# Dilated attention written out as 112 units, a batch's tail inside the next batch, values through DRAM

## What was changed

The projection stage computes the values too, once for each token, adds the bias, puts a block of 16 ones beside each head's 16 values and stores this in DRAM. Two value buffers are filled from there by DMA, in the order of the three branches; both stacks and both value buffers are requested inside the projection stage. The heads of the value weights are permuted so that the heads of one offset lie together. The attention is one sequence of 112 units with three score banks of one unit each and five buffers of exponentials; a unit is weighted three steps after its scores; maxima of the next batch are taken two at a step from step 8 on; the tail of a batch is distributed over fixed steps of the next one. The norm is applied by ScalarE as scale and shift (`Settled`, a class moved up unchanged).

```diff
-def split_projection(nc, k, tag, src_q, src_k, wq, wk, bias, q_dram, k_dram, stacks):
...
+HEAD_ORDER = (0, 2, 1, 3)
+
+def head_slot(h):
+    return 4 * HEAD_ORDER.index(h % 4) + h // 4
+
+class Values:
+    LOADS = 16 * 9
...
+    def load(self, sp, i):
+        ve, done = self.ve[i % 2], self.loaded[i]
+        rows = self.dram[i * SEQ:(i + 1) * SEQ, :, :]
+        sp.wait_ge(self.stored[i], 16 * TILES)
+        sp.dma_start(ve[:, 0:TILES, :, :], rows.rearrange("(j p) h d -> p j h d", p=P)).then_inc(done, 16)
+        for j in (4, 5):
+            for odd in range(2):
+                heads = slice(8 * odd, 8 * odd + 8)
+                src = rows[(j - 4) * 256:(j - 3) * 256, heads, :].rearrange("(p two) h d -> two p h d", two=2)[odd]
+                sp.dma_start(ve[:, j, heads, :], src).then_inc(done, 16)
+        for q in range(4):
+            heads = slice(head_slot(q), head_slot(q) + 4)
+            src = rows[:, heads, :].rearrange("(p four) h d -> four p h d", four=4)[q]
+            sp.dma_start(ve[:, 6, heads, :], src).then_inc(done, 16)
+
+def first_projection(nc, k, wq, wk, wv, bias, bv, q_dram, k_dram, stacks, values):
...
+        @block.tensor
+        def _(pe):
+            for i in range(B):
...
+                for t in range(TILES):
+                    tok = slice(i * SEQ + t * P, i * SEQ + (t + 1) * P)
+                    if i >= 1:
+                        pe.wait_ge(v_kept.sem, v_kept.at(i - 1, t + 1))
+                    for c in range(KD):
+                        last = pe.matmul(pv[t][:, 0:D], k["xT"][:, c, tok], wv[:, c, :], start=(c == 0), stop=(c == KD - 1))
+                    last.then_inc(v_done.sem, 1)
...
+        @block.vector
...
+                if i >= 1:
+                    dve.wait_ge(values.stored[i - 1], 16 * TILES)
+                for t in range(TILES):
+                    dve.wait_ge(v_done.sem, v_done.at(i, t + 1))
+                    dve.tensor_tensor(vx[:, t, :, 0:DH], pv[t][:, 0:D].rearrange("p (h d) -> p h d", d=DH),
+                                      bv[:, :].rearrange("p (h d) -> p h d", d=DH), ALU.add).then_inc(v_kept.sem, 1)
+        @block.sync
...
+            for i in range(B):
+                store(i)
+                if i < 2:
+                    sp.wait_ge(stored[i].sem, stored[i].at(0, 16 * 2 * NM))
+                    stacks.load(sp, i, i)
+                store_values(i)
+                if i >= 1:
+                    if i - 1 < 2:
+                        values.load(sp, i - 1)
+            for n in range(2):
+                sp.wait_ge(stored[n].sem, stored[n].at(1, 16 * 2 * NM))
+            sp.wait_ge(values.stored[B - 1], 16 * TILES)
+
+PROBS = 5
+WEIGH_LATER = 3
+SCORE_BANKS = 3
+UNITS = QUADS * BLOCKS
+MAX_FIRST, MAX_PER_STEP = 8, 2
+
+def quad_step(g, later):
+    return BLOCKS * g + BLOCKS - 1 + WEIGH_LATER + later
+
+KEEP_AT = {quad_step(g, 1): g for g in range(QUADS)}
+TURN_U_AT = {quad_step(g, 2): g for g in range(QUADS)}
...
+OUT_AT = {quad_step(3, 6): 0, quad_step(3, 8): 1}
...
+KEEP_X_AT = {quad_step(3, 14): 0, quad_step(3, 16): 1}
+MAXIMA_DONE = MAX_FIRST + UNITS // MAX_PER_STEP
+FIRST_BRANCHES_AT, KEEP_FIRST_AT, LAST_BRANCH_AT = MAXIMA_DONE, MAXIMA_DONE + 1, MAXIMA_DONE + 2
...
 def dilated_attention(nc, k, w, stacks, values, wo, bo):
...
         @block.sync
         def _(sp):
-            stacks.load(sp, 1, 1)
             sp.dma_start(k["x"][:, :, :], w["x"]).then_inc(x_loaded, 16)
             sp.dma_start(k["ctxT"][:, :, :], w["ctxT"]).then_inc(ctx_loaded, 16)
...
+            for i in range(B):
+                sp.wait_ge(m_best.sem, m_best.at(i, 2))
+                sp.dma_start(stacks.q[i % 2][MAX_ROW:ROWS, :, :], mt[:, :]).then_inc(m_row[i % 2].sem, 16)
+                if 1 <= i < B - 1:
+                    sp.wait_ge(t_done.sem, t_done.at(i - 1, UNITS))
+                    stacks.load(sp, i + 1, (i + 1) % 2)
+                    sp.wait_ge(exp_read.sem, exp_read.at(i - 1, UNITS))
+                    values.load(sp, i + 1)
...
+            for s in range(LAST_STEP + 1):
+                if s < B * UNITS:
+                    scores(s)
+                for n, (i, u) in enumerate(max_units(s)):
+                    if u == 0:
+                        stacks.wait_loaded(pe, i, i % 2)
+                    maximum(i, u)
+                if 0 <= s - WEIGH_LATER < B * UNITS:
+                    weighted(s - WEIGH_LATER)
+                for i, g in each_task(TURN_U_AT, s):
+                    turn_u(i, g)
+                for i, c in each_task(TURN_Y_AT, s):
+                    turn_y(i, c)
+                for i, two in each_task(OUT_AT, s):
+                    project(i, two)
+                for i, kk in each_task(TURN_X_AT, s):
+                    turn_x(i, kk)
+                i, u = s // UNITS + 1, s % UNITS
+                if i < B and u == FIRST_BRANCHES_AT:
+                    first_branches(i)
+                if i < B and u == LAST_BRANCH_AT:
+                    last_branch(i)
```

More of the change, by code:

```diff
@@ new lines, in _, with store, store_values @@
+        @block.sync
+        def _(sp):
+            def store(i):
+                for j in range(NM):
+                    dst = q_dram if j < KD else k_dram
+                    rows = slice((j % KD) * P, (j % KD + 1) * P)
+                    sp.wait_ge(hi_ready.sem, hi_ready.at(i, j + 1))
+                    sp.dma_start(dst[0, rows, batch_cols(i)], hi[:, i % 2, j, :]).then_inc(stored[i % 2].sem, 16)
+                    sp.wait_ge(lo_ready.sem, lo_ready.at(i, j + 1))
+                    sp.dma_start(dst[1, rows, batch_cols(i)], lo[:, i % 2, j, :]).then_inc(stored[i % 2].sem, 16)
+            def store_values(i):
+                sp.wait_ge(ones_set, TILES)
+                for t in range(TILES):
+                    sp.wait_ge(v_kept.sem, v_kept.at(i, t + 1))
+                    at = i * SEQ + t * P
+                    sp.dma_start(values.dram[at:at + P, :, :], vx[:, t, :, :]).then_inc(values.stored[i], 16)
+            for half in range(2):
+                stacks.set_edges(sp, k["edges"], half)
+            for i in range(B):
+                store(i)
[3 more added lines that the diff above has]
+                store_values(i)
+                if i >= 1:
+                    if i - 1 < 2:
[3 more added lines that the diff above has]
+            sp.wait_ge(values.stored[B - 1], 16 * TILES)
@@ new lines @@
+PROBS = 5
[7 more added lines that the diff above has]
+TURN_U_AT = {quad_step(g, 2): g for g in range(QUADS)}
+DIVIDE_AT = {quad_step(g, 3): g for g in range(QUADS)}
+TURN_Y_AT = {quad_step(1, 5): 0, quad_step(3, 4): 1}
+KEEP_Y_AT = {quad_step(1, 6): 0, quad_step(3, 5): 1}
+OUT_AT = {quad_step(3, 6): 0, quad_step(3, 8): 1}
@@ new lines, with each_task @@
+ADD_AT = {quad_step(3, 7): 0, quad_step(3, 9): 1}
+APPLY_AT = quad_step(3, 12)
+TURN_X_AT = {quad_step(3, 13): 0, quad_step(3, 15): 1}
+KEEP_X_AT = {quad_step(3, 14): 0, quad_step(3, 16): 1}
+MAXIMA_DONE = MAX_FIRST + UNITS // MAX_PER_STEP
+FIRST_BRANCHES_AT, KEEP_FIRST_AT, LAST_BRANCH_AT = MAXIMA_DONE, MAXIMA_DONE + 1, MAXIMA_DONE + 2
+LAST_STEP = (B - 1) * UNITS + max(KEEP_X_AT)
+def each_task(table, s):
+    for i in range(B):
+        if s - i * UNITS in table:
+            yield i, table[s - i * UNITS]
@@ new lines, in max_units, with dilated_attention, sb, sig @@
+def max_units(s):
+    i, u = s // UNITS + 1, s % UNITS - MAX_FIRST
+    if i >= B or u < 0 or u * MAX_PER_STEP >= UNITS:
+        return []
+    return [(i, u * MAX_PER_STEP + n) for n in range(MAX_PER_STEP)]
+def dilated_attention(nc, k, w, stacks, values, wo, bo):
+    with Stage(nc) as ctx:
+        def sb(name, shape, dt=F32):
+            return ctx.enter_context(nc.sbuf_tensor(f"a_{name}", shape, dt))
+        def sig(name, per):
+            return Signal(ctx, nc, f"a_{name}", per)
+        def ps(name):
+            return ctx.enter_context(nc.psum_tensor(f"a_{name}", [P, SEQ], F32))
+        mx = sb("mx", [P, MAX_SLOTS, H], F16)
+        mrow = sb("mrow", [H, 2, SEQ])
+        mt = sb("mt", [H, SEQ], F16)
+        probs = sb("probs", [P, PROBS, 4, P])
+        us = sb("us", [P, 2, SEQ])
+        recip = sb("recip", [P, 2, TILES, 4])
+        y = sb("y", [P, TILES, D])
+        yT = sb("yT", [P, KD, SEQ])
+        max_bank = [ps(f"max{n}") for n in range(2)]
+        score = [ps(f"score{n}") for n in range(SCORE_BANKS)]
+        u_bank = [ps(f"u{n}") for n in range(2)]
+        misc = ps("misc")
+        norm = Settled(ctx, nc, k, "a")
+        s_done, s_max = sig("s_done", UNITS), sig("s_max", UNITS)
+        m_turned, m_first, m_best = sig("m_turned", 2), sig("m_first", 1), sig("m_best", 2)
+        m_row = [sig(f"m_row{n}", 16) for n in range(2)]
+        t_done, exp_done, exp_read = sig("t_done", UNITS), sig("exp_done", UNITS), sig("exp_read", UNITS)
+        u_kept, u_turned, recip_ready, y_kept = (sig(n, QUADS) for n in ("u_kept", "u_turned", "recip_ready", "y_kept"))
+        y_turned, yT_kept = sig("y_turned", KD), sig("yT_kept", KD)
```

(219 more changed lines are left out.)

254 lines of the change are left out of this document (104 added, 150 removed).

## The computation

```python
SEGMENTS = ((128, 1), (256, 2), (512, 4))

def _branch(q, k, v, w, r):
    ...
    idx = (h % r)[:, None] + jnp.arange(eff)[None, :] * r
    pos = jnp.arange(n_seg)[None, :, None] * w + idx[:, None, :]
    hh = h[:, None, None]
    qg = q[:, hh, pos]
    kg = k[:, hh, pos]
    vg = v[:, hh, pos]
    scores = jnp.einsum('bhsid,bhsjd->bhsij', qg, kg)
    causal = jnp.tril(jnp.ones((eff, eff), bool))
    scores = jnp.where(causal, scores, jnp.finfo(scores.dtype).min)
    m = scores.max(-1, keepdims=True)
    p = jnp.exp(scores - m)
    s = p.sum(-1, keepdims=True)
    o = jnp.einsum('bhsij,bhsjd->bhsid', p, vg) / s
    lse = m[..., 0] + jnp.log(s[..., 0])
    ...

outs, lses = zip(*[_branch(q, k, v, w, r) for w, r in SEGMENTS])
O = jnp.stack(outs)
L = jnp.stack(lses)
m = L.max(0)
wts = jnp.exp(L - m)
y = (wts[..., None] * O).sum(0) / wts.sum(0)[..., None]
y = y.transpose(0, 2, 1, 3).reshape(b, t, c)
return y @ o_w + o_b
```

## Baseline

| | before |
|---|---|
| median of 3 runs | 1797.91 us (1794.61 to 1812.21) |
| profiled execution, own time | 1799.26 us |
| its span in the trace | 1796.4 us |
| busy TensorE matmul / weight load | 1452.8 us (81%) / 865.3 us (48%) |
| busy VectorE / ScalarE / GpSimd | 899.3 us (50%) / 559.6 us (31%) / 272.0 us (15%) |
| mean granted TensorE clock | 0.873 |
| DMA | 126.25 MB, mean 70 GB/s |

### Its profile

One profiled execution on the slowest core, in us unless ns is written; L12 is line 12 of the kernel. 1 busy time (PEld: TensorE's weight loads), 2 busy tenths in 40 slices (PEclk: granted clock), 3 DMA queues, 4 the chain that ended last, 5 costly groups with the idle time before them and its releaser, 6 DMA issues. The chain is left out here.

```text
span 1796.4 us, 28703 instructions
## 1 busy us (share of the span) xinstructions
PE 1452.8 (81%) x9626; PEld 865.3 (48%) x9655; DVE 899.3 (50%) x2074; ACT 559.6 (31%) x1061; POOL 272.0 (15%) x236
## 2 busy tenths in 40 slices
PE   7597978689983079999964468998989959899997
PEld 4266656446553067878743341342434224444544
DVE  2455545133335545445457657675756043636353
ACT  2022322311123333333331320454545721212121
POOL 0000000000007723333046210000000010000000
PEclk9588989889995589999976675898989989999999
DMA  4914040020406735445133056123220040000000
GB/s 151 162 65 48 5 45 1 6 90 12 158 0 192 276 117 149 137 136 147 53 120 99 24 82 101 72 24 37 31 30 1 1 191 1 12 0 12 0 12 12
DMA packets 69648, 126.25 MB, mean 70 GB/s; under 512 B 8561, under 2 KB 52538, under 8 KB 68282
## 3 DMA queue, kind: packets, MB, share of 16 engines
q1 hardware_dynamic: 60730, 111.45, 24.9%
q0 software_dynamic: 3072, 8.39, 1.4%
q10 hardware_dynamic: 5760, 5.25, 0.8%
HBM read 86.72 MB, written 38.01 MB: 69 GB/s over the span
## 5 line engine op out<-in xcount | busy, mean ns | idle before, releaser
L2256 DVE CUSTOM_DVE_ANT_0 c_masked<-c_bank,c_masks 128x512 f32<-128x512 f32 x256 | 165.5, 689 | 74.6 <-PE c_bank L2132 74.0
L2232 ACT ACTIVATE c_probs<-c_score 128x512 f32<-128x512 f32 x256 | 145.6, 602 | 109.6 <-PE c_score L2161 102.7
L1395 PE MATMUL e_h<-e_xh,m_wh 128*128 128x128 f16 x640 | 129.1, 225 | 0.0
L1395 PE MATMUL e_h<-e_xl,m_wh 128*128 128x128 f16 x640 | 126.6, 221 | 0.0
L1395 PE MATMUL e_h<-e_xh,m_wl 128*128 128x128 f16 x640 | 126.4, 221 | 0.0
L2132 PE MATMUL c_bank<-c_ks,c_qs 65*128 65x512 f16 x256 | 113.0, 447 | 7.6 <-PEq L47 5.6
L2449 DVE CAST f_high<-f_hf 128x512 bf16<-128x512 f32 x96 | 44.4, 463 | 144.7 <-ACT f_hf L2430 143.6
L1447 ACT ACTIVATE e_hf<-e_h,e_b_in 128x128 f32<-128x128 f32 x320 | 91.3, 369 | 75.3 <-PE e_h L1395 75.2
L640 DVE TENSOR_REDUCE a_mx<-a_bank 128x4 f16<-128x512 f32 (+2 forms) x192 | 82.3, 466 | 60.3 <-PE a_bank L485 58.1
L2160 PE MATMUL c_score<-c_masks,ident 128*128 128x512 f16 x256 | 101.0, 395 | 10.6 <-DMA c_ks<-k_parts 9.9
L1406 PE MATMUL e_y<-m_wh,e_hh 128*128 x320 | 89.8, 280 | 19.7 <-issue 15.0
(11 more groups left out here) (368 smaller groups left out, 2976.7 us busy)
## 6 DMA issues: line engine op xcount, KB each, us to landing
g_raw<-in_moe_w SPq DMA_DIRECT2D x32, 512.0 KB, 4.8
e_raw<-in_ffn_w SPq DMA_DIRECT2D x32, 352.0 KB, 3.3
ffn_high<-e_raw_high SPq DMA_DIRECT2D x32, 176.0 KB, 1.9
ffn_low<-e_raw_low SPq DMA_DIRECT2D x32, 176.0 KB, 1.9
f_wl<-ffn_low SPq DMA_DIRECT2D x1, 5632.0 KB, 22.8
x_slots<-x_zeros SPq DMA_DIRECT2D x1, 5120.0 KB, 17.7
e_xt<-x_slots SPq DMA_DIRECT2D x40, 128.0 KB, 2.0
y_slots<-e_y ACTq DMA_DIRECT2D x40, 128.0 KB, 3.4
```

The costliest lines, as they stand in the source:

```text
L1395: last = pe.matmul(hb[half * GROUPS + g][:, n * P:(n + 1) * P], weights(ws, base + (c * HID + hc * P), P), xs[:, half, c * P:(c + 1) * P], ...
L2232: act.activation(probs[:, n % 2, h, :], score[p % SCORE_BANKS][:, :], ACT.Exp).then_inc(exp_done.sem, 1)
L2256: dve.tensor_tensor_reduce(masked[:, u % 2, :], banks[u % MAX_BANKS][:, :], mask_q[:, t, :], 1.0, MASKED, ALU.add, ALU.max, mx[:, t, h:h + ...
```

## Measured

The edit cost 0.57% of the run time.

The changed kernel takes 1810.38 us (median of 20 runs, 1800.31 to 1817.73), the kernel before 1799.76 us (20 runs). The ratio is 1.0057 with a 95% interval of 1.0044 to 1.0071: 0.0057 x 1800 = 10 us slower. The profiled execution took 1810.28 us.

What follows compares the result with a forecast made beforehand. DMA was taken to bound the projection's end, TensorE the attention. Projection 42 us more, attention 26 us less and first values 8 us less: 42 - 34 = +8 us on 1798, rounded to 1805 us; range 1775 to 1832.

Steps and rivals of the forecast that it cites:

- That the projection is bound by its transfers: Projection stage: DMA engines limit it towards its end; the stage ends only when the last store has landed.
- the forecast's 16.3 MB: Projection stage: 6.3 MB before, plus 2.1 MB stacks, 4.2 MB value stores and 3.7 MB value loads.
- The 90 us assumed for that stage: Projection stage: 90 us taken, 42 us more, between 121 us at the old rate and 83 us at share 1.0.
- The 8 us saved before the first exponential: Before the attention steps: the first batch's values outside the loop give 8 us more gain.
- The 47 us for a steady batch of the attention: Attention: 28 steps with maxima about 33 us; with the tail's products and dearer reductions 47 us a batch.
- The 33 us for two late stacks: Attention: stacks land after 22 us, wanted after some 8; two 14 us waits and slow restarts, 33 us.
- The 218 us for the attention: First exponential to last copy: three batches 141, last 27, drain 17, stack waits 33; 26 us less than 244.
- strongest way to a faster kernel: Value transfers to all 128 partitions run well above the old rate, stack waits stay at 8 us: 1770 us.

## Afterwards

### Why the prediction was nearly right

The forecast was 8 us more, as a near balance between a longer projection stage and a shorter attention; 10 us more were measured. The main cause is the projection stage: it grew from 47.8 to 82.0 us because the change queues 10 MB more inside it (a second load of stacks, four value stores, two value loads) and the stage ends only when the last store has landed. With the second load of stacks alone requested in the attention stage again, the kernel took 1791.93 us in place of 1810.38 us and the stage 64.3 us; with both value loads moved there as well it took 1783.77 us and the stage 55.2 us, with the same bytes moved.

Point by point:

- **That the projection is bound by its transfers** was right. The DMA share over the stage rose from 0.68 to 0.90, at 200 GB/s over 82 us, 16.4 MB, which is the forecast's 16.3 MB. The other reading, that the chain of value stores through one buffer sets the end, was tested with a second buffer: TensorE's waits for the buffer (7.3 and 13.3 us) went, the stage did not end earlier, and the kernel took 1812.44 us.
- **The 90 us assumed for that stage** were 8 us too many. The step was a mean rate of about 180 GB/s taken between the old rate, 134 GB/s, and the rate of a full queue scaled from it, 197 GB/s, by which the forecast had 83 us. That lower figure was nearer, in part by chance, since no one rate holds. The windows show two kinds of transfer: loads of stacks at 116 to 118 GB/s and value loads and stores at 375 to 379 GB/s, both with the queue full. Taken apart, 2.1 MB at 117 and 7.9 MB at 375 GB/s give 18 + 21 = 39 us of added queue time; 34.2 us were measured; the old stage, at a DMA share of 0.68, had gaps that could be filled.
- **The 8 us saved before the first exponential**, by the first batch's value products leaving, were 8.1 us.
- **The 47 us for a steady batch of the attention** were 2 us too few: with the stack loads of batches 2 and 3 left out, a batch took 49.1 us.
- **The 33 us for two late stacks** were right in kind and a little large. The waits were 11.1 and 11.9 us, against two of 8.15 us before. Leaving the loads out made the kernel 28 us faster. So part of what the written-out order gained goes back into this wait: before, the last of the tail and the value products lay between the request for the stacks and their use, and now only eight steps do, while the request still comes after the scores of the batch two before.
- **The 218 us for the attention** were 13 us too few, the step that failed: 231.5 us were measured. Its unit prices came from a stretch at full clock. In the changed kernel the first steps ran at a granted clock of 0.50 from 136 to 160 us: five steps without maxima took 7.8 us where five later ones took 4.5 us, four with maxima and a turn took 13.8 us where the later price is 7.7 us, and three scores alone 2.6 in place of 1.4 us. That is about 11 us. The three steady batches add 3 x 2 = 6 us and the cheaper waits take off 5 us, which makes 12 of the 13 us.

Two other traces bear this price out. The attention of the kernel with a second value buffer in the projection has the same instructions, and its clock rose about 11 us after the first score; in the kernel with the loads requested late it rose after about 5 us, in the changed kernel after about 25 us. In the three traces the two waits for stacks sum to the same within 0.3 us. First exponential and last copy of the attention, with the second buffer and then with the loads late:

```profile
137.94 0.60 ACT L763 ACTIVATE a_probs<-a_score 128x512 f32<-128x512 f32 x1 [5.12 <-PE a_score L651]
...
363.56 0.58 ACT L755 COPY xT<-a_misc 128x512 f32<-128x512 f32 x1 [1.21 <-PE a_misc L702]
```

```profile
110.09 0.60 ACT L763 ACTIVATE a_probs<-a_score 128x512 f32<-128x512 f32 x1 [5.10 <-PE a_score L651]
...
332.00 0.58 ACT L755 COPY xT<-a_misc 128x512 f32<-128x512 f32 x1 [1.20 <-PE a_misc L702]
```

That is 226.2 and 222.5 us against 231.5 us: some 13 and 20 us less at half clock go with 5 and 9 us less attention. So the slow stretch has about the price read from the steps. These are single executions, and no edit was made to set the length of the stretch.

The kernel before entered its steps at full clock, directly behind the first batch's value products. Its windows around them, and the products in TensorE's timeline:

```profile
core 0: us, PE busy (x) PEld busy (x) DVE busy (x) ACT busy (x) POOL busy (x), PEclk, DMA share, GB/s
96.00:109.30 13.30, 12.29 (x58) 10.76 (x57) 4.37 (x14) 0.57 (x1) 0.71 (x1) 0.81 0.04 14
109.30:165.60 56.30, 53.70 (x605) 40.27 (x606) 29.93 (x76) 18.21 (x21) 2.68 (x2) 1.00 0.20 25
```

```profile
97.89 10.44 PE L515 MATMUL a_bank<-wv,a_xb 128*128 128x256 f32 x48
```

The clock rises in the first window, which the value products fill, and the first batch's steps run at 1.00. In the changed kernel TensorE instead waits there for VectorE, ScalarE and a transfer. The Trainium skill says, in "TensorE: Matmul & The Clock Gate", section "What's actually happening", that the throttled state is the default and activity releases it. The kernel before agrees in direction, as its clock rises with the value products; in the changed kernel the clock stayed at 0.50 through 23.20 us in all of which TensorE was busy, so being busy alone did not release it.

Why the changed kernel enters its steps slowly is argued and not shown. That the products are missing there is supported by one run: with eighteen extra products at the end of the projection stage, up to the first maxima, the maxima ran at 1.00, the clock fell in the gap between maxima and steps, and the steps still began at 0.50. Products in that gap itself were not tried. Why the clock then came back after 5, 11 or 25 us stays open; the products were missing in all three traces.

The total came out close because two errors cancelled, 8 us too much for the projection and 13 us too little for the attention. So the small error of the total is luck; the two stages were right in direction and missed by 8 and 13 us. The forecast's strongest way to a faster kernel, 1770 us, asked for fast value transfers and for stack waits that stay at 8 us. The first came true, at 375 GB/s, the second did not, with 11.1 and 11.9 us.

### What to carry to other kernels

When work moves from an engine to the DMA queue, price its transfers in the stage where they are queued, and kind by kind from the rows, not at one mean rate. A stage that ends on the landing of its last store is lengthened by every load queued ahead of that store, also by loads that nobody in the stage waits for; here they were free one stage later, under 35 us of maxima in which the changed kernel's queue had a share of 0.32. Before taking unit prices from a steady stretch, see whether the new order still enters the loop at that stretch's clock.

### What the hardware showed that was not expected

The same full queue moved 116 GB/s or 375 GB/s, depending on the transfer. A load of stacks writes 16 partitions with each DMA, a value load 128. The Trainium skill, "SBUF — State Buffer", section "Door 1: The DMA port swizzle", says that DMA bandwidth depends on how many of SBUF's ports the partitions reach, and gives 104 GB/s for partitions 0 to 15. The 116 to 118 GB/s of these loads lie near it, some 12% above; no run here changed the number of partitions alone.

The clock came back at very different times after the steps began, with TensorE busy in all of that time. The changed kernel's was still 0.50 through 23.20 us that were 23.20 us busy. The trace with two value buffers reached 0.95 in the window that begins 11 us after its first score:

```profile
148.00:153.00 5.00, 5.00 (x65) 3.18 (x64) 3.06 (x5) 2.12 (x4) 0.00 (x0) 0.95 0.00 0
```

The kernel with all loads late reached 1.00 some 5 us after its first score at 109 us:

```profile
112.00:114.00 2.00, 2.00 (x22) 1.04 (x24) 0.00 (x0) 1.01 (x3) 0.00 (x0) 0.61 1.03 434
114.00:116.00 2.00, 2.00 (x30) 1.05 (x30) 0.00 (x0) 1.17 (x2) 0.14 (x1) 1.00 0.84 275
```

The executions of that kernel spread from 1773.5 to 1795.9 us, and the profiled one was the fastest; this is why its gain is given by medians and by the stage, not by the two spans.
